# The causal mask added by VectorE in the score bank instead of by a matmul of TensorE

## What was changed

In tiles of more than one group (tiles 4 to 15 of each batch, 96 of 128) the mask's matmul is left out. VectorE adds the mask to the diagonal block in the score bank, signals a new semaphore, waits for it, and then takes the maximum of the last group. In those tiles the last score matmul now ends the group and signals; tiles 0 to 3 stay as they were. Where a tile has no chunk job (the last four of the kernel), the wait that stood ahead of the mask's matmul moves ahead of the last score matmul.

```diff
--- before.py
+++ after.py
@@ -174,6 +174,7 @@
         xT_hi_set = sem("xT_hi_set")
         hT_hi_set = sem("hT_hi_set")
         silu_done = sem("silu_done")
+        masked = sem("masked")
         max_part = sem("max_part")
         max_merged = sem("max_merged")
         max_done = sem("max_done")
@@ -314,6 +315,14 @@
 
             on, i = turns(t)
             return it * GROUPS_BEFORE[TILES] + (on * GROUPS_BEFORE[TILES] + GROUPS_BEFORE[i] + g)
+
+        def masked_late(i):
+
+            return groups(i) > 1
+
+        def masks(tiles):
+
+            return sum(masked_late(t % TILES) for t in range(tiles))
 
         def maxima(tiles):
 
@@ -1080,6 +1089,10 @@
                                 rest_of_p(t - 1, 2)
                             dve.wait_ge(scores_done, after_group(it, t, c + 1))
                             lo, hi = score_cols(t, c)
+                            if c == groups(i) - 1:
+                                dve.tensor_tensor(psS[:, hi - P:hi], psS[:, hi - P:hi], mask[:, :],
+                                                  ALU.add).then_inc(masked, 1)
+                                dve.wait_ge(masked, masks(t + 1))
                             dve.tensor_reduce(chunk_max[:, c:c + 1], psS[:, lo:hi], AX.X, ALU.max).then_inc(max_part, 1)
                             if c == 0 and has(4):
                                 h_magics(t - 4)
@@ -1458,15 +1471,18 @@
                         first = (on * TILES * P + lo - moved(t)) % (RING * ROWS)
                         keys = slice(first, first + hi - lo)
                         diagonal = c == groups(i) - 1
+                        by_matmul = diagonal and not masked_late(i)
                         for k in range(KH):
                             ahead = None
                             if diagonal and k == 0 and work and work[0][0] == "pair":
 
                                 chunk = work[0][1] // 2
                                 ahead = y_loaded[chunk % 2], y_landed(it, chunk * CHUNK)
+                            elif diagonal and k == KH - 1 and has(6) and not work and masked_late(i):
+                                ahead = ln2, after_tile(it, t - 6, 3, 1)
                             mm = three(psS[:, lo:hi], qT_hi[:, par, k, q], qT_lo[:, par, k, q],
-                                       yT_hi[:, k, keys], yT_lo[:, k, keys], k == 0, k == KH - 1 and not diagonal, ahead)
-                        if diagonal:
+                                       yT_hi[:, k, keys], yT_lo[:, k, keys], k == 0, k == KH - 1 and not by_matmul, ahead)
+                        if by_matmul:
                             if has(6) and not work:
 
                                 pe.wait_ge(ln2, after_tile(it, t - 6, 3, 1))
```

## The computation

```python
q = (y @ Wq + bq) / sqrt(256);  k = y @ Wk + bk;  v = y @ Wv + bv
scores = where(causal, einsum('bqd,bkd->bqk', q, k), -inf)
x = layernorm(y + (softmax(scores) @ v) @ Wo + bo)
gate, up = fp4_linear(x, w_gate), fp4_linear(x, w_up)      # 256 -> 704
x = layernorm(x + fp4_linear(silu(gate) * up, w_down))     # 704 -> 256
```

## Where the time went without the edit

| What | Value |
| --- | --- |
| median of 3 runs | 2071.26 us (2071.21 to 2075.07) |
| the profiled execution's own time, its span | 2071.15 us, 2069.3 us |
| mean granted clock of TensorE | 0.995 of full |
| busy TensorE, VectorE, ScalarE, GpSimd | 98%, 71%, 66%, 63% of the span |
| chain that ended last | TensorE 88%, VectorE 5%, GpSimd 3%, ScalarE 3% |
| the mask's matmul (line 1473) | 128 of 128 columns, 230 ns each |

### Its profile

One profiled execution on the slowest core, in us unless ns is written; L12 is line 12 of the kernel. 1 busy time (PEld: TensorE's weight loads), 2 busy tenths in 40 slices (PEclk: granted clock), 3 DMA queues, 4 the chain that ended last, 5 costly groups with the idle time before them and its releaser, 6 DMA issues.

```text
span 2069.3 us, 39181 instructions
## 1 busy us (share of the span) xinstructions
PE 2022.3 (98%) x14174; PEld 1914.4 (93%) x14174; DVE 1474.6 (71%) x3605; ACT 1372.3 (66%) x2771; POOL 1302.9 (63%) x1294
## 2 busy tenths in 40 slices
PE   6899999999999999999999999999999999999997
PEld 5799999999999999999999999999999999999997
DVE  7776677766877668776687666876678666777667
ACT  3666677665776667766587666876667766776654
POOL 0665568655786548765587554875568655686554
PEclk9999999999999999999999999999999999999999
DMA  2000000000000000000010000000000000000000
GB/s 84 13 20 23 13 27 26 23 23 9 27 27 23 22 23 26 27 13 23 19 30 23 13 23 23 27 27 22 13 23 27 24 22 12 27 27 23 13 11 19
DMA packets 58773, 47.36 MB, mean 23 GB/s; under 512 B 7442, under 2 KB 58323, under 8 KB 58579
## 3 DMA queue, kind: packets, MB, share of 16 engines
q1 hardware_dynamic: 57760, 44.85, 7.4%
q10 hardware_dynamic: 818, 0.00, 0.0%
HBM read 19.99 MB, written 16.78 MB: 18 GB/s over the span
## 4 chain that ended last, share of the span: by engine, by line
PE 88%; DVE 5%; POOL 3%; ACT 3%; issue 1%; DMA 1%; SPq 0%; POOLq 0%; DVEq 0%; ACTq 0%
PE psS L1217 14%; PE psS L1213 14%; PE psS L1214 14%; PE psO L1213 9%; PE psO L1217 9%; PE psO L1214 9%; PE psA L1340 3%; PE psA L1387 2%; PE psB L1340 2%; PE psC L1213 2%; PE psC L1214 1%; PE psC L1217 1%; PE psS L1328 1%; PE psB L1387 1%; PE psC L1254 1%
## 5 line engine op out<-in xcount | busy, mean ns | idle before, releaser
L1213 PE MATMUL psS<-wgu_hi,xT_hi 128*128 128x352 f32 x1024 | 340.9, 333 | 0.0
L1217 PE MATMUL psS<-wgu_hi,xT_lo 128*128 128x352 f32 x1024 | 330.6, 323 | 0.0
L1214 PE MATMUL psS<-wgu_lo,xT_hi 128*128 128x352 f32 x1024 | 330.1, 322 | 0.0
L1213 PE MATMUL psO<-v_hi,pT_hi 128*128 128x256 f32 x1088 | 316.1, 291 | 2.8 <-DVE pT_lo L954 2.4
L1217 PE MATMUL psO<-v_hi,pT_lo 128*128 128x256 f32 x1088 | 307.6, 283 | 0.0
L1214 PE MATMUL psO<-v_lo,pT_hi 128*128 128x256 f32 x1088 | 307.4, 283 | 0.0
L396 POOL TENSOR_TENSOR xv<-xv,xp 128x256 f32<-128x256 f32 x126 | 92.7, 736 | 329.3 <-DVE xp L975 329.3
L760 ACT ACTIVATE probs<-psS,exp_bias 128x128 f32<-128x128 f32 (+15 forms) x128 | 149.7, 1169 | 224.7 <-DVE exp_bias L1096 223.3
L429 POOL TENSOR_TENSOR ffn<-ffn,hinv 128x704 f32<-128x704 f32 x127 | 176.6, 1390 | 179.3 <-DVE hinv L1038 178.4
L436 POOL TENSOR_TENSOR ffn<-ffn 128x704 f32<-128x704 f32 x127 | 216.0, 1701 | 103.9 <-DVE ffn L975 103.9
L1024 DVE TENSOR_TENSOR ffn<-ffn,psS 128x704 f32<-128x704 f32 x127 | 112.7, 888 | 188.8 <-PE psS L1217 173.3
(11 more groups left out here) (210 smaller groups left out, 6230.5 us busy)
## 6 DMA issues: line engine op xcount, KB each, us to landing
y_in<-in_L_attn_y_all SPq DMA_DIRECT2D x32, 512.0 KB, 4.4
out<-x SPq DMA_DIRECT2D x128, 128.0 KB, 2.0
hT_x<-hT_hi SPq DMA_DIRECT2D x244, 32.0 KB, 1.9
nx<-in_L_ffn_w_down SPq DMA_DIRECT2D x1, 704.0 KB, 8.8
ffn<-in_L_ffn_w_gate SPq DMA_DIRECT2D x1, 640.0 KB, 4.6
ffn<-in_L_ffn_w_up SPq DMA_DIRECT2D x1, 640.0 KB, 6.7
probs<-in_L_attn_Wq SPq DMA_DIRECT2D x1, 256.0 KB, 5.0
probs<-in_L_attn_Wk SPq DMA_DIRECT2D x1, 256.0 KB, 5.3
```

Of the source, the lines that this page charges most:

```text
L1213: pe.matmul(dst, a_hi, b_hi, start=first, stop=False)
L1214: pe.matmul(dst, a_hi, b_lo, start=False, stop=False)
L1217: return pe.matmul(dst, a_lo, b_hi, start=False, stop=last)
```

## Measured

The kernel needs nearly the same time, 0.18% less.

The changed kernel took 2068.14 us in the median of 16 runs (2065.71 to 2070.89); the kernel before, run beside it, 2071.55 us. The ratio is 0.9982 with a 95% interval of 0.9976 to 0.9989: a gain of some 3.4 us, clear of the noise, but two fifths of the 8.8 us that were forecast. The page of the profiled execution after (its own time 2066.10 us): its head, the busy times, the chain that ended last by engine, and VectorE's maximum of a score group.

The account below looks back on a forecast made before the run. The prediction took TensorE, busy 98% of the span, to bound the kernel. A saving of 48 x 0.07 + 48 x 0.15 = 10.6 us, less 2 us for waits in tiles 13 to 15, gave 2062.5 us, range 2057.5 to 2069.0.

Parts of the forecast that it names:

- What the mask's matmul costs TensorE: Late tiles on TensorE: 0.07 us ahead of transposes, 0.15 us ahead of a projection, 48 tiles each, 10.6 us saved.
- What the add costs VectorE: VectorE's 128x128 add in the score bank: 0.3 us, with the wait 0.35 to 0.4 us ahead of the maximum.
- That VectorE gets the delay back where it waits for the up product: VectorE, 71% busy, makes up the add's 0.35 to 0.4 us delay in its wait for the up product.
- the slack is 1.8 us: Exponential ends near 1204.96, TensorE first needs its bank at 1206.83; the slack holds the delay several times.
- The 2 us taken off for the last group's products with v in tiles 13 to 15: Where the last group's copy follows the exponential, TensorE may run into the delay in its products with v: 2 us.
- The way to the other side that the prediction named: Delay reaches TensorE in tiles 4, 5, 13 to 15: 40 at 0.4 us, 16 us against 10.6 saved, about 2077 us.
- the bound of 0.2%: Whole kernel's time: chance 0.80 of faster by over 0.2%, 0.13 within 0.2%, 0.07 slower by over 0.2%.

## Looking back

### Why the prediction missed the size

The main cause: in tiles 4 and 5 of each batch VectorE's add of the mask delays the exponential, and through it three operands of the down product that follows in the same step: hT_hi, the rounded part of the hidden activations, which ScalarE copies; hT_lo, the remainder, which VectorE makes; and the rows hT_x, which SyncE fetches from hT_hi by DMA. TensorE waits for the last two, so half of what the later tiles save is lost there (3.5 of 6.9 us by the traces of seven batches). Without the matmul and without an add the kernel gained 9.1 us, with the add 3.4 us. With the add in tiles 6 to 15 alone the kernel gained 7.4 us; with the add in tiles 4 and 5 alone it took 2.4 us more than before.

- What the mask's matmul costs TensorE: right within the interval of the runs. The prediction took 0.07 us ahead of transposes and 0.15 us ahead of a projection, 10.6 us in all, from distances between starts and not from the matmul's row of 0.23 us. With the matmul left out and nothing put in its place the kernel took 9.1 us less (ratio 0.9957, 0.9944 to 0.9969, which is 6.4 to 11.6 us), and the steps with a projection in tiles 10, 11, 14 and 15 are 0.13 to 0.15 us shorter.
- What the add costs VectorE: right. 0.3 us was estimated and 0.295 us measured, and in tile 4 of batch 5 the exponential's bias starts 0.34 us later in its step.
- That VectorE gets the delay back where it waits for the up product: wrong in tiles 4 and 5. Its wait ahead of the gated product there (1.06 us in tile 5, the same before and after) is ended by ScalarE's silu, which stands behind the late exponential, the copies of hT_hi and a table load on ScalarE, and so moves with the delay. In batch 5 VectorE carries 0.29 us from tile 4 into tile 5, where with the second add the bias is 0.63 us late.
- That the slack is 1.8 us, from the exponential's end to the gate product that takes its bank, read in tile 12: this is the step that failed. It holds for that reader and that tile, and the same slack is still 1.45 us after. The reader that came first was another one: the down product, which needs hT_lo and the rows hT_x that SyncE fetches once ScalarE has copied hT_hi, with five operations between that copy and the exponential. By the landing times in the trace, that fetch landed 0.42 us (median) ahead of its matmul in tiles 4 and 5 before the change, and at least 1.7 us (median) in each of the other tiles; in batch 5 the change began it 0.34 us later in tile 4 and 0.62 us later in tile 5, and TensorE waited for it in 11 of the 14 steps of tiles 4 and 5 in batches 1 to 7. The down product's first matmul, which needs hT_lo, waited too, in six of the seven steps of tile 5.
- Which of the two waits weighs more is shown only in part. The kernel that kept the add everywhere and put the copies of hT_hi ahead of two other operations of ScalarE in tiles 4 and 5, which began the fetch 0.66 us earlier in tile 5 of batch 5, had no waits at hT_x where the change had 3.3 us, and came down to 7.0 us under the kernel before, while the waits at hT_lo stayed (1.1 us). But 3.0 of the 3.3 us were three fetches that landed late, and such fetches made TensorE wait without the add too (2.1 us with neither matmul nor add, 1.2 us before), so not all of this gain is a loss that the add had caused. At the median over the batches the change's steps are 0.1 us longer in tile 4 and 0.5 us in tile 5 than with neither matmul nor add, some 5 us over eight batches, and in such a step the two waits cost about the same. There the copies put first gain 0.2 us in the two tiles and lose 0.16 us in tile 6, where TensorE then waits for GpSimd's scaled x; by these traces, then, that kernel gains over the change because late fetches do not hold TensorE up.
- The sum for the two tiles, from the trace of the change over seven batches: 3.0 us more waits than before (0.9 at hT_lo, 2.1 more at hT_x), and 1.5 us for 15 more restarts of 0.1 us each, less 0.9 us for the mask's matmuls left out (7 x 0.13 us, an estimate from the starts), give 3.6 us; the steps grew by 3.5 us. How many fetches land late differs between executions, so the 2.1 us would come out otherwise in another one.
- The 2 us taken off for the last group's products with v in tiles 13 to 15: the wait is real, but it is smaller and in fewer places. Only in the last batch, where no chunk job stands between the scores and the products, do tiles 13 and 14 grow, by 0.16 and 0.22 us, where without the add they shrink by 0.11 and 0.13; that is 0.6 us in all (the last step, tile 15, has no step behind it to measure it by).
- The way to the other side that the prediction named, new waits in tiles 4, 5 and 13 to 15, did begin in tiles 4 and 5, but it priced 40 tiles at 0.4 us; it was 16 tiles, and the gain in the others outweighed them. So the direction was right and the time lay within the range, which was 11.5 us wide and bears out no step of the working; the gain of 3.4 us fell short of the 8.8 us forecast and of the bound of 0.2%.

The fetch from the first issue to the last landing took 2.38 us (median), before and after, so whatever delays its issue delays its rows in full. The Trainium skill (DMA: Bandwidth & Descriptors, section on the anatomy of one DMA) gives about 2.0 us as the part of a DMA's time that does not depend on its size, there for the path through GpSimd. Here, from SyncE, one of these 32 KB copies took 1.8 us (median) from issue to landing by the page of the profile after, and 1.9 us before, which agrees in size.

### What to carry to other kernels

When work moves from the busiest engine to one with idle time, follow its delay to every later reader on the critical engine, through the other engines and the DMAs they release, in the shortest step as well as in a long one; the slack to the nearest reader of the same buffer says little. Move the work only in those steps that have the slack: here the ten late tiles from 6 on gained twice what all twelve did. Look at late landings as well as the usual one: little slack ahead of a DMA's reader turns each of them into a wait. A short matmul between others costs what the distance of its neighbours' starts says, and a wait of TensorE costs its length and some 0.1 us for the restart.

### What was not expected of the hardware

- After a wait the second matmul starts 0.22 us behind the first, and not 0.12, for 256 columns: in one such place before the change the weight load of the first starts only with it (both at 1060.85) and that of the second 0.10 us later, where a load usually starts 0.12 us ahead of its matmul. So even a wait of 0.04 us costs 0.14 us.
- The fetch has a long tail: 13 of 122 before and 9 of 122 after landed more than 0.7 us later than the usual 2.38 us (up to 4.4 us), in changing tiles. In the other tiles none of that made TensorE wait; in tiles 4 and 5 after the change it made single waits of 1.2 and 1.4 us. What makes them late was not tried.
- The spread of the runs goes with the granted clock: of the 16 runs of the changed kernel the three at 0.997 took 2065.71 to 2066.72 us and the three at 0.993 took 2069.85 to 2070.89 us. The two profiled executions had 0.995 and 0.997, so their difference of 5 us is larger than that of the medians.
